# Copying the edge basis to all lanes by TensorE products instead of by DMA

## The diff under test

The basis comes in another order (one row of all edges for each basis value). Preparation splits it into two 16-bit halves, value and scaled rest, in eight chunks: ScalarE rounds to 16 bits, VectorE subtracts, ScalarE scales and rounds the rest, and SyncE stores both to DRAM. In the edge loop a group loads 16 rows of 1,024 16-bit numbers (32 KB) and TensorE copies them to the 128 lanes: eight products a group of 16 x 512 numbers with a fixed 0/1 matrix `pick` (its lower rows carry the inverse scale), into two PSUM banks `ps_b` in turn. ScalarE copies u from PSUM to SBUF, and VectorE makes z in eight pieces of 512 columns, from `ps_b` and u. The banks come from `ps_m`, now single, and from `ps_iota`, whose readers now read SBUF. The order of the calls on TensorE, VectorE and ScalarE is rearranged for the pieces.

```diff
+            def basis_in(i):
+                sp.dma_start(bas[i % 2], basis_rows[:, i * BW:(i + 1) * BW]).then_inc(S[f"bas{i % 2}"], 16)
+
+            for i in range(2):
+                basis_in(i)
+            for i in range(BP):
+                sp.wait_ge(S["bas_lo"], i + 1)
+                for h in range(2):
+                    sp.dma_start(half_rows[h, :, i * BW:(i + 1) * BW], bas16[i % 2][:, h, :]).then_inc(S[f"bas_out{i % 2}"], 16)
+                if i + 2 < BP:
+                    basis_in(i + 2)
...
+            for i in range(BP):
+                act.wait_ge(S[f"bas{i % 2}"], 16 * (i // 2 + 1))
+                if i >= 2:
+                    act.wait_ge(S[f"bas_out{i % 2}"], 32 * (i // 2))
+                nc.scalar.copy(bas16[i % 2][:, 0, :], bas[i % 2]).then_inc(S["bas_hi"], 1)
+                act.wait_ge(S["bas_rest"], i + 1)
+                nc.scalar.activation(bas16[i % 2][:, 1, :], bas[i % 2], ACT.Copy, scale=LO).then_inc(S["bas_lo"], 1)
...
+            for i in range(BP):
+                dve.wait_ge(S["bas_hi"], i + 1)
+                nc.vector.tensor_tensor(bas[i % 2], bas[i % 2], bas16[i % 2][:, 0, :], ALU.subtract).then_inc(S["bas_rest"], 1)
...
-        basis = [sb("basis", [P, 4, EG], F32), spare[:, 0:4 * EG].rearrange("p (b e) -> p b e", b=4)]
+        basis = two(sb, "basis", [2 * NB, EG], F16)
+        u = [sb(f"u{i}", [P, 512], F32) for i in range(4)]
...
         unit = two(sb, "unit", [P, TILES, UC], F8)
         ps_u = two(ps, "ps_u", [P, 512])
-        ps_m = two(ps, "ps_m", [P, ET, D])
+        ps_b = two(ps, "ps_b", [P, 512])
+        ps_m = ps("ps_m", [P, ET, D])
         ps_w = ps("ps_w", [P, 2, W])
-        ps_iota = ps("ps_iota", [P, P])
         ps_c = two(ps, "ps_c", [P, 512])
...
-            for h in range(2):
-                rows = basisT[bass.ds(2 * g + h, 1), :].to_broadcast([D, 4 * EG])
-                eng.dma_start(to[h * D:(h + 1) * D, :, :].rearrange("p b e -> p (b e)"), rows).then_inc(signal, 16)
+            eng.dma_start(to[:, :], basis16[:, bass.ds(g * EG, EG)]).then_inc(signal, 16)
...
-                    sp.wait_ge(S["z_done"], 4 * t + 2 * q)
+                    sp.wait_ge(S["z_done"], 16 * t + 8 * q + 8)
...
+                def take_u(t, q, h):
+                    act.wait_ge(S[f"u{q}"], 2 * t + h + 1)
+                    act.wait_ge(S["z_done"], 16 * t + 8 * q + 4 * h + 4)
+                    nc.scalar.copy(u[2 * q + h][:, :], ps_u[h][:, :]).then_inc(S["u_out"], 1)
 
                 def empty(t, q, blocks):
                     g = 2 * t + q
@@ -651,19 +699,29 @@
                         got = ps_c[(UB * q + i) % 2][:, 0:TILES * BD].rearrange("p (k j) -> p k j", j=BD)
                         nc.scalar.copy(unit[q][:, :, BD * i:BD * i + n], got[:, :, 0:n], saturate=False).then_inc(S["emptied"], 1)
 
+                for h in range(2):
+                    take_u(0, 0, h)
                 with act.Fori(0, STEPS) as t:
                     for q in range(2):
-                        empty(t, q, range(0, UB - 1))
+                        following = (t, 1) if q == 0 else (t + 1, 0)
+                        for h in range(2):
+                            take_u(*following, h)
+                            empty(t, q, [h])
+                        empty(t, q, range(2, UB - 1))
                         act.wait_ge(S["m_done"], 4 + 4 * t + 2 * q + 2)
...
-                nc.vector.tensor_copy(ps_iota[:, :], T["iota_w"][:, :]).then_inc(S["iota"], 1)
...
-                    nc.vector.tensor_tensor(to_node[q][:, :, :], ps_iota[:, 0:W].unsqueeze(1).to_broadcast([P, ET, W]), places, ALU.is_equal).then_inc(S[f"to{q}"], 1)
+                    nc.vector.tensor_tensor(to_node[q][:, :, :], T["iota_w"][:, 0:W].unsqueeze(1).to_broadcast([P, ET, W]), places, ALU.is_equal).then_inc(S[f"to{q}"], 1)
...
-                    nc.vector.tensor_tensor(lane_hot[q][:, :, :], ps_iota[:, :].unsqueeze(1).to_broadcast([P, UB, P]), lanes, ALU.is_equal).then_inc(S["lanes"], 1)
+                    nc.vector.tensor_tensor(lane_hot[q][:, :, :], T["iota_n"][:, 0:P].unsqueeze(1).to_broadcast([P, UB, P]), lanes, ALU.is_equal).then_inc(S["lanes"], 1)
...
-                def multiply(t, q, h):
-                    n = 4 * t + 2 * q + h
-                    dve.wait_ge(S[f"loaded{q}"], 32 * t + 32)
-                    dve.wait_ge(S[f"u{q}"], 2 * t + h + 1)
-                    dve.wait_ge(S["m_done"], n + 1)
-                    nc.vector.tensor_tensor(z[2 * q + h][:, :, :], ps_u[h][:, :].unsqueeze(1).to_broadcast([P, 4, 512]), basis[q][:, :, 512 * h:512 * h + 512], ALU.mult).then_inc(S["z_done"], 1)
+                def multiply(t, q, n):
+                    g, h, k = 2 * t + q, n // 4, n % 4
+                    if k == 0:
+                        dve.wait_ge(S["u_out"], 2 * g + h + 3)
+                        dve.wait_ge(S["m_done"], 2 * g + h + 1)
+                    dve.wait_ge(S["copied"], 8 * g + n + 1)
+                    nc.vector.tensor_tensor(z[2 * q + h][:, k, :], ps_b[n % 2][:, :], u[2 * q + h][:, :], ALU.mult).then_inc(S["z_done"], 1)
...
                         place_to(t, q)
+                        multiply(*following, 0)
                         place_from(t + 1, q)
-                        multiply(*following, 0)
-                        place_cells(*following, range(0, 2))
                         multiply(*following, 1)
+                        place_cells(*following, [0, 1])
+                        multiply(*following, 2)
+                        place_cells(*following, [2])
+                        multiply(*following, 3)
                         place_lanes(*following)
+                        multiply(*following, 4)
+                        place_cells(*following, [3])
+                        multiply(*following, 5)
+                        place_cells(*following, [4])
+                        multiply(*following, 6)
+                        place_cells(*following, [5])
+                        multiply(*following, 7)
                         add(g)
-                        place_cells(*following, range(2, UB))
+                        place_cells(*following, range(6, UB))
...
                     if h == 0:
                         pe.wait_ge(S[f"from{q}"], t + 1)
                         pe.wait_ge(S[f"rows{q}"], 16 * ET * (t + 1))
-                    pe.wait_ge(S["z_done"], 4 * t + 2 * q + h + 1)
+                    pe.wait_ge(S["u_out"], 4 * t + 2 * q + h + 1)
                     pe.sem_inc(S["passed"], 1)
                     mm(ps_u[h][:, :], window[q][:, h, :], from_node[q][:, 512 * h:512 * h + 512], start=True, stop=False)
                     for i in range(HT):
@@ -813,31 +882,45 @@
                         last = mm(ps_u[h][:, i * P:(i + 1) * P], gathered[q][:, HT * h + i, 1, :], T["id_lo"][:, :], start=False, stop=(i == HT - 1))
                     last.then_inc(S[f"u{q}"], 1)
 
+                def copy_basis(t, q, n):
+
+                    if n == 0:
+                        pe.wait_ge(S[f"loaded{q}"], 16 * t + 16)
+                    pe.wait_ge(S["z_done"], 8 * (2 * t + q) + n + 15)
+                    pe.sem_inc(S["passed"], 1)
+                    mm(ps_b[n % 2][:, :], T["pick"][:, n % 4, :], basis[q][:, 512 * (n // 4):512 * (n // 4) + 512], start=True, stop=True).then_inc(S["copied"], 1)
+
                 for h in range(2):
                     join(0, 0, h)
+                for n in range(8):
+                    copy_basis(0, 0, n)
                 with pe.Fori(0, STEPS) as t:
                     for q in range(2):
                         g = 2 * t + q
                         following = (t, 1) if q == 0 else (t + 1, 0)
-                        join(*following, 0)
-                        count(g, q, [0])
-                        join(*following, 1)
-                        count(g, q, [1])
+                        for h in range(2):
+                            join(*following, h)
+                            copy_basis(*following, h)
+                            count(g, q, [h])
                         for h in range(2):
                             sum_half(1 - q, t + q, g, h)
+                            copy_basis(*following, 2 + h)
                             count(g, q, [2 + h])
-                        pe.wait_ge(S[f"tanh{q}"], t)
+                        pe.wait_ge(S[f"tanh{1 - q}"], t + q)
                         pe.sem_inc(S["passed"], 1)
-                        mm(ps_m[q][:, :, :].rearrange("p t d -> p (t d)"), T["bias_ones"][:, :], T["bias_rows"][:, :, :].rearrange("p t d -> p (t d)"), start=True, stop=False)
-                        for h in range(2):
-                            pe.wait_ge(S["z_done"], 4 * t + 2 * q + h + 3)
-                            pe.sem_inc(S["passed"], 1)
-                            for i in range(HT):
-                                for k in range(4):
```

(100 more changed lines are left out.)

8 lines of the change are left out of this document (3 added, 5 removed).

## The program it belongs to

```python
p1 = tanh(p @ pp_W1 + pp_b1) @ pp_W2 + pp_b2
inter = concatenate([p1[idx_i], p1[idx_j]], axis=-1)
inter = inter @ pi_W1 + pi_b1
inter = inter @ pi_W2 + pi_b2
inter = (inter @ pi_W3).reshape(E, 64, 8)
i1 = einsum('ecb,eb->ec', inter, basis)
i1 = tanh(i1 @ ii_W1 + ii_b1) @ ii_W2 + ii_b2
out = segment_sum(i1, idx_j, num_segments=12500)
```

## Baseline

| | before |
|---|---|
| time, median of 3 runs | 7728.77 us (7648.23 to 7872.84) |
| time of the profiled execution | 7574.68 us |
| its span | 7573.0 us |
| PE, DVE, ACT, POOL busy | 7038.8, 2881.3, 2032.7, 1594.0 us |
| edge stage, roughly | 330 to 3,500 us of the span |
| edge groups between 2,000 and 3,000 us (stores of count blocks) | 63 |
| transfers of one group: basis | 2 x 1024.0 KB |
| transfers of one group: count store, target positions, windows | 784.0, 256.0, 2 x 32.0 KB |
| gathers | 8 a group, each 128 rows of 512 bytes |

### Profiler output for the unedited kernel

How to read it: one execution, slowest core, us unless ns; L and a number is a source line. 1 busy time by engine, 2 the same in 40 slices (tenths; PEclk the granted TensorE clock), 3 DMA queues, 4 the chain that set the end, 5 groups by cost and what they waited for, 6 DMA issues and landing times.

```text
span 7573.0 us, 134499 instructions
## 1 busy us (share of the span) xinstructions
PE 7038.8 (93%) x44322; PEld 4812.3 (64%) x44322; DVE 2881.3 (38%) x4748; ACT 2032.7 (27%) x3278; POOL 1594.0 (21%) x1655
## 2 busy tenths in 40 slices
PE   3699999998899999996999999999999999999998
PEld 2478887787788778885555555555555555555554
DVE  6577776776677777774300000021000000111000
ACT  2355555554555555552000000000000000000000
POOL 2244544444445444441000000000000000000000
PEclk8588888887888888886999999999999999999999
DMA  3499999999999999996777878877888888888776
GB/s 89 119 231 236 242 233 225 238 230 220 221 238 238 243 239 233 232 236 154 251 267 277 279 267 277 280 269 275 290 289 292 290 293 288 295 288 290 270 269 217
DMA packets 781658, 1876.45 MB, mean 248 GB/s; under 512 B 120372, under 2 KB 151668, under 8 KB 756119
## 3 DMA queue, kind: packets, MB, share of 16 engines
q1 hardware_dynamic: 728264, 1766.23, 79.4%
q0 software_dynamic: 52352, 108.63, 5.5%
q10 hardware_dynamic: 946, 0.26, 0.0%
HBM read 1701.07 MB, written 173.84 MB: 248 GB/s over the span
## 4 chain that ended last, share of the span: by engine, by line
PE 52%; DVE 0%; SPq 0%; issue 0%; DMA 0%; DVEq 0%; ACT 0%
PE ps_a L1262 48%; PE ps_t L1306 1%; PE ps_t L1308 1%; PE ps_t L1305 1%; PE ps_t L1274 1%; PE ps_t L1310 0%; PE ps_t L1289 0%; PE ps_t L1290 0%; SPq L992 0%; DVE h L99 0%; DVE sq L106 0%; DVE tmp L1130 0%; DVE xc L94 0%; DVE sq L95 0%; DVE small L96 0%
## 5 line engine op out<-in xcount | busy, mean ns | idle before, releaser
L1262 PE MATMUL ps_a<-ring,table 128*128 128x448 fp8e4 x19208 | 3654.7, 353 | 44.1 <-DVE table L107 44.1
L1262 PEld LDWEIGHTS ps_a<-ring,table 128*128 128x128 f16 x19208 | 1879.8, 98 | 1795.1 <-DVE table L107 45.2
L652 ACT CAST unit<-ps_c 128x490 fp8e4<-128x490 f32 (+1 forms) x2548 | 1677.2, 663 | 1439.8 <-PE ps_c L789 1129.4
L619 POOL DMA_INDIRECT gathered<-u_source,plan x1576 | 1516.1, 962 | 1826.9 <-PE ps_u L813 1134.7
L837 PEld LDWEIGHTS ps_m<-M_sb,z 128*128 128x128 f32 x9408 | 1419.7, 222 | 79.5 <-issue 51.6
L837 PE MATMUL ps_m<-M_sb,z 128*128 128x64 f32 x9408 | 1401.7, 300 | 0.0
L789 PE MATMUL ps_c<-cell_hot,lane_hot 128*128 128x490 f16 x2548 | 1039.3, 421 | 209.9 <-issue 207.9
L703 DVE TENSOR_SCALAR cell_hot<-iota_n,cell 128x490 f16<-128x490 f16 x2561 | 779.9, 362 | 366.8 <-PE ps_c L789 360.3
L1086 ACT COPY agg<-ps_a 128x448 f32<-128x448 f32 x196 | 104.3, 532 | 2929.2 <-PE ps_a L1262 2929.2
L1060 POOL COPY hst<-h 128x896 f32 x28 | 26.1, 933 | 3904.6 <-PE ps_t L1274 2462.8
L1207 DVE TENSOR_TENSOR hb<-ps_t,inv 128x448 f32<-128x448 f32 x42 | 26.2, 624 | 1449.0 <-PE ps_t L1308 1449.0
(11 more groups left out here) (209 smaller groups left out, 3390.2 us busy)
## 6 DMA issues: line engine op xcount, KB each, us to landing
ring<-counts SPq DMA_DIRECT2D x392, 1848.0 KB, 7.2
ring<-counts SPq DMA_DIRECT2D x196, 1792.0 KB, 7.1
basis<-in_basisT SPq DMA_DIRECT2D x198, 1024.0 KB
x_sb<-in_basisT SPq DMA_DIRECT2D x198, 1024.0 KB
counts<-unit SPq DMA_DIRECT2D x196, 784.0 KB
dst_all<-dst_local SPq DMA_DIRECT2D x198, 256.0 KB
gathered<-u_source,plan POOLq DMA_INDIRECT x1576
window<-u_target SPq DMA_DIRECT2D x396, 32.0 KB
```

Source lines behind the costliest of these rows:

```text
L619: pool.indirect_dma_start(gathered[q][:, i, :, :].rearrange("p s d -> p (s d)"), None, Us, bass.IndirectOffsetOnAxis(ap=T["plan"][:, at:at ...
L652: nc.scalar.copy(unit[q][:, :, BD * i:BD * i + n], got[:, :, 0:n], saturate=False).then_inc(S["emptied"], 1)
L1262: last = mm(ps_a[:, b, 0:BC].rearrange("p (u c) -> p u c", u=BU), table[n % 2][:, k, :], cells, start=(k == 0), stop=(k == TILES - 1))
```

## On the chip

Change in run time: +1.0%.

| | before | after |
|---|---|---|
| time, median of 36 runs each | 7662.56 us | 7689.89 us |
| lowest to highest | 7562.75 to 7916.27 us | 7669.98 to 7705.23 us |
| span of the profiled execution | 7573.0 us | 7678.2 us |
| first to last `join` of the edge loop (start of the products from `window`) | 334.6 to 3485.6 us | 390.9 to 3588.1 us |
| edge loop, us a group (that stretch / 196) | 16.08 | 16.31 |

Against the 20 executions of the kernel before that lie within 1.5% of its fastest, the changed kernel is slower by 1.0% (ratio 1.0100, 95% interval 1.0082 to 1.0118); against all 36 the medians are 0.4% apart. Either way the time stayed about the same, where a clear gain had been forecast, 7,390 us. In the two profiled executions (7574.68 and 7679.93 us) the difference is 105 us: the loop starts 56.3 us later, lasts 46.2 us longer, and the rest is 2.7 us.

What follows compares the result with a forecast made beforehand. Transfers were taken to bound the edge stage; afterwards TensorE's 12.6 + 1.7 us, plus 0.6 us waits, made 14.9 us a group. 7,575 - 250 + 50 = 7,375 us profiled, taken as 7,390 us unprofiled, range 7,250 to 7,580.

Steps and rivals of the forecast that it cites:

- The transfers bound the stage, and their shortages cost a second time by the clock.: Edge stage: transfers busy 99% of a 15.9 us group; TensorE runs dry for 5.25 us, then returns at half clock.
- about half had been forecast: Edge loop: taking away 2 MB of a group's 3.6 MB drops transfers to about half of the group's time.
- an undisturbed group of the kernel before: Edge stage on TensorE: the core of one 1,024-edge group at full clock without shortages, 12.6 us.
- A copy costs 0.21 us at full clock.: Edge loop on TensorE: eight added products of 512 columns, 0.21 us each, 1.7 us a group, giving 14.3 us.
- VectorE and TensorE, tied by two small banks, wait for each other some 0.6 us a group.: Edge loop: 0.6 us of waits, above all at copies after the wide lane comparison, giving 14.9 us a group.
- VectorE needs 12.5 us a group.: Edge loop: VectorE's 11.6 us a group plus some 0.6 us fixed parts for eight pieces, perhaps 12.5 us.
- The preparation grows by 45 to 50 us.: Preparation: eight chunks pass ScalarE, VectorE and ScalarE in turn, VectorE's keys come afterwards; plus 45 to 50 us.
- The 5.5 us for a chunk: Preparation: each of eight chunks passing ScalarE, VectorE and ScalarE in turn takes about 5.5 us.
- The strongest way to slower: short gaps hold the clock at half.: Edge loop: TensorE-VectorE round trips halve the clock for a third of groups; mean 18.6 us, kernel about 8,100; slower 0.07.
- 7,375 us for the profiled execution: Whole kernel, from the profiled run: 7,575 less 250 in the edge loop plus 50 in preparation.
- the group of the kernel before, put at 16.2 us: Edge loop from about 330 to 3,500 us: 196 groups falling from 16.2 to 14.9 us save 250 us.

## Looking back

### Why the prediction was wrong

Forecast were 7,390 us, with a range of 7,250 to 7,580; measured were 7,690. The main cause: each of the eight copies of the basis in a group cost TensorE about 0.43 us where 0.21 us was forecast, because a product with 16 rows stands between products of 128 rows, and on either side of it no weights are loaded under the product that is running. With the copies padded with zeros to 128 rows, and nothing else changed in the loop, a group fell from 16.31 to 14.65 us and the kernel from 7,690 to 7,362 us, 4% below the kernel before.

1. *The transfers bound the stage, and their shortages cost a second time by the clock.* Right. The loop's DMA share fell from 0.99 to 0.33 (about half had been forecast), the granted clock rose from 0.85 to 1.00, and the long idle times of TensorE were gone. What the change took away was worth about what was said: with the copies left out of the loop a group took 12.90 us, against 16.08 before and 12.6 us for an undisturbed group of the kernel before.

2. *A copy costs 0.21 us at full clock.* This is the step that failed. The price was read from one product of 512 columns to the next instruction, but that product had 128 rows, and so had its neighbours; it was then given to a product of 16 rows. In the changed kernel the copy starts 0.31 us after the product before it (a count product), the next load starts 0.31 us after the copy, and that load is bare: a step of 1.04 us became 1.56. Padded to 128 rows it became 1.26. The term was put at 8 x 0.21 = 1.7 us and measured 16.31 - 12.90 = 3.41 us, which over 196 groups is some 335 us more, a little over the whole distance between the forecast of 7,390 and the measured 7,690 us.

   The warning stood in the profile of before. Its bias product has 33 rows, and the timeline shows the same step on either side of it:

```profile
2040.69 0.37 PE L789 MATMUL ps_c<-cell_hot,lane_hot 128*128 128x490 f16 x1
2040.99 0.39 PE L831 MATMUL ps_m<-bias_rows,bias_ones 33*128 33x512 f16 x1
2041.31 1.11 PE L837 MATMUL ps_m<-M_sb,z 128*128 128x64 f32 x8
```

From one start to the next this is 0.30 and 0.32 us, where 0.21 is usual. The bias product has 512 columns too, and was the row to take the price from.

What counts is on which side of a border the row count lies: with 64 rows the kernel took 7,703 us, with 72 rows 7,360 us. The Trainium skill, in "TensorEngine Tiling (Array Packing)", sections "Available Configurations" and "Key Properties", lists modes of 128, 64 and 32 rows and says that "changing tiling mode (not just tile) drains the TensorE". The traces agree with such a cost at the change of mode: with every copy issued twice, the second followed the first after 0.23 us, and only the steps in and out of the pair cost 0.30 us. That the mode is what changes is the word of the Trainium skill; the runs show the border between 64 and 72 rows and the loads that wait.

3. *VectorE and TensorE, tied by two small banks, wait for each other some 0.6 us a group.* Too high. TensorE's copies waited 5.0 us for VectorE in the whole run. With 128-row copies, whose shorter group leaves VectorE less slack, the group is 14.65 us, against 12.90 + 8 x 0.22 = 14.66, so nothing is left for waits. The group without copies is 0.3 us over 12.6.

4. *VectorE needs 12.5 us a group.* Near: 749.73 us of 1,000 at 16.3 us a group are 12.2 us. It does not set the pace of the changed kernel. Without the copies it is busy 94%, so at 12.90 us a group it has little room left.

5. *The preparation grows by 45 to 50 us.* Right in kind, somewhat low: the loop starts 56.3 us later. The 5.5 us for a chunk came out (from the first subtraction at 33.3 us to the eighth at 71.8), since ScalarE's two passes and VectorE's one stand in a chain. What the forecast left out is the wait for the first chunk: with the split left out of the preparation VectorE went on with its own work at 9.8 us, with the split its first subtraction began only at 33.3. Its search for records starts at 84.4 us, not 21.1, and 7 of these 63 us are hidden by what follows. With the split left out (and the basis replaced by other numbers) the loop started 57.6 us earlier and the kernel took 48 us less.

6. *The strongest way to slower: short gaps hold the clock at half.* That did not happen; the clock stood at 1.00 from 600 to 3,400 us of the loop. The kernel gained nothing although the clock was at full speed. The loss is in TensorE's own time: between the products with M no load runs for 0.26 us before a copy's own and 0.23 us after it, while the profile counts TensorE as busy.

The sum by what was measured: the loop of the kernel before, 196 x 16.08 us; the shortages away, 196 x (12.90 - 16.08) = -623 us; copies as columns, 196 x 1.75 = +343; their few rows, 196 x 1.66 = +325; preparation +56. Together +101 us, against 105 us between the two profiled executions.

Against the forecast's own sum, 7,375 us for the profiled execution where 7,680 was measured: the copies +335 us; the waits, put at 0.6 us a group where 12.90 - 12.6 = 0.3 came on top, -59; the group of the kernel before, put at 16.2 us (and at 15.9 in another line) where it is 16.08, +24; preparation +6, the rest +3. Together +309 us, against 305; so the other errors were small and partly cancelled each other.

### What to carry to other kernels

When a cheap product is put among large ones, take its price from a product with the same number of rows, and look at the loads before and after it, not at the streaming time alone: here 16 rows cost twice as much as 128. Pad such a product over 64 rows with zeros. Putting several products of few rows side by side would pay the steps in and out once for all of them, but where each copy was doubled the granted clock fell to half for long stretches, so measure that first. And a stage whose clock and transfers are cured need not become faster: compare the start-to-start time of one recurring step in both traces.

### What the runs showed that I had not expected

- Products of 16 or 64 rows between products of 128 rows: 0.43 us each in the mean of a group, against 0.22 us with 72 or 128 rows, all with 512 columns at full clock (16.31 and 16.34, and 14.66 and 14.65 us a group, less the 12.90 of the group without copies, by eight).
- With each 16-row copy doubled, the granted clock fell to 0.50 for long stretches (0.79 in the mean from 1,000 to 2,000 us), though the profile shows TensorE busy 99.4% of that time, and though the same kernel with single copies kept 1.00. This made the group 22.0 us, where it takes 17.8 us at full clock. Why the clock falls there stays open; "busy" in the profile includes the steps between the two kinds of product, and what TensorE does in them no view shows.
- The spread of the time shrank with the transfers: 36 runs of the kernel before lie between 7,563 and 7,916 us, 36 of the changed one between 7,670 and 7,705.
